# A graph block on one core: four tiles' statistics and the range check on ScalarE, warm-up products, edges turned later, aggregates in halves with a build between

## The chip, the core and the metric

The kernel runs on one core of a Trainium2 chip. The core has TensorE (PE in the profile; PEld is its weight load), VectorE (DVE), ScalarE (ACT), GpSimd (POOL) and SyncE (SP, which only issues DMA transfers here). The engines run their own instruction streams in order and meet through semaphores. The metric is the device time of the whole kernel in microseconds. The kernel before takes 130.95 us, the median of three runs from 129.99 to 131.89 us.

## The reference, cut to what matters

```python
# x: (1024, 512); src, dst, edge_weight: (33792,), sorted by dst
h = jnp.maximum(_layernorm(x, axis=-1), 0.0)
def gcn(h, W, b, act):
    support = h @ W
    msg = adj_vals[:, None] * support[src]
    agg = jax.ops.segment_sum(msg, dst, num_segments=N)
    return act(agg + b)
h = gcn(feat, W0, b0, jax.nn.relu)
h = gcn(h, W1, b1, lambda x: x)
pooled = jax.ops.segment_sum(h, graph_ids, num_segments=G) / counts   # graph_ids all zero
g = jax.nn.sigmoid(pooled)[graph_ids]
z = jax.nn.relu(g @ gW1 + gb1)
z = jax.nn.relu(z @ gW2 + gb2)
z = jax.nn.relu(z @ gW3 + gb3)
return x + z + (g @ gWs + gbs)
```

All nodes belong to graph 0, so everything behind the first `gcn` layer comes down to one row of 512 numbers.

## The kernel before, in words

**Support stage.** x is held as 8 tiles of 128 rows, `xn[:, m, :]`. A tile's mean and variance come from `statistics(m)` (one bn_stats) and `aggregates`/`means` on DVE for tiles 0 to 5, and from accumulating activations on ACT for the sums of tiles 0, 1, 6, 7 and the squares of 6, 7. Then ACT writes `h0` = relu(x - mean) (`normalise`, L647), PE transposes it into `ps_m` (`transpose_h0`, L830), ACT rounds it into `h0t_hi` (`h0t_out`, L653) and DVE takes the rest into `h0t_lo` (`h0t_low`, L337). W0 is split the same way: `w0_high` (ACT, L704) and `w0_low` (DVE, L330). PE makes the tile's support from three groups of four products of 512 columns (L836): high (`support_high`), low (`support_low`), and with `w0_lo` (`support_last`). ACT (`sup_high`, L658) and DVE (`sup_low`, L342) move it out of `ps_g[:, m % 2]`, scaled by `rstd`, as `sup_hi` and `sup_lo`. Since `ps_g` has two halves, `support_high(m)` waits until `sup_low(m - 2)` is done.

**Edges.** DVE counts from `dst_flat` where each of 128 windows of 8 nodes starts; POOL then gathers up to 384 edges for each window with three indirect DMAs (L281). DVE makes five rows of them (`edge_sources`, `edge_destinations`, `edge_weights`: `edge5`, which lies in `words`), PE transposes these (`transpose_edges`, L867), ACT spreads them into `pairs` (`edge_values`, L664 to L671). `range_check` (DVE, L392 to L398) with a one-column product of PE (L953) makes `flag`: 1 lets DVE, ACT and PE each take the fast branch, 0 a slow general one.

**Adjacency.** 16 halves h of 64 columns. For each, DVE writes `oh_lo` (`onehot_lo`, L405) and two parts of `words` (`weighted`, L450), from `factors` (L423 to L439, once for four halves); PE sums them up in 48 narrow products (`build`, L886). The buffers are two deep: `onehot_lo(h)` waits for `build(h - 2)`. ACT moves two halves to `at_hi` (`at_high`, L681); for tile 0 and 1 ACT also makes `at_lo`, after `take_high` of PE (L895); for the others DVE does (`at_low`, L464).

**Aggregates.** For each of 8 row tiles i PE runs 24 products of 512 columns in a row (`aggregate`, L903 to L905), after a `seed` from ACT; `build(2i+4)` and `build(2i+5)` follow on PE. `h1_out` (ACT) and a sum on DVE end in one row, which goes through W1, gW1, gW2, gW3 and gWs on PE (`row_layer`, L1016, biases by `row_bias`, L925); DVE adds it to x (L629) and SP writes the output.

All orders are written out by hand: an engine stands still at its next wait even where later work is ready.

Of the kernel before, what the change touches and what calls it, by code (L numbers as in the profile page):

```python
# [32 lines left out]
ALU = mybir.AluOpType  # L33
# [5 lines left out]
P = 128  # L39


def gnn_block(nc, x, src, dst, edge_weight, W0, b0, W1, b1, gW1, gb1, gW2, gb2, gW3, gb3, gWs, gbs, out):
# [33 lines left out]
    with ctx:  # L76
# [33 lines left out]
        in_range = sb("in_range", [P, 1], F16)  # L110
        d_ends = sb("d_ends", [P, 4])
# [26 lines left out]
        x_sums = sb("x_sums", [P, 2, 4])  # L138
# [54 lines left out]
        s_const, s_ident, s_ones, s_neg, s_iota = (sem(k) for k in ("s_const", "s_ident", "s_ones", "s_neg", "s_iota"))  # L193
# [58 lines left out]
        def _(pool):  # L252
# [11 lines left out]
            iota(iota_s[:, :, :], [[1, WIN], [0, 2]], 0, s_const)  # L264
            iota(iota_d[:, :, :], [[2, 2], [1, NE]], 0, s_const)
# [20 lines left out]
        def _(dve):  # L286
# [192 lines left out]
            statistics(0)  # L479
            dve.wait_ge(s_cnt, 1)  # L480
# [13 lines left out]
            statistics(1)  # L494
# [4 lines left out]
            aggregates(0)  # L499
            v.tensor_scalar(ntn[:, 0, 0:2], mv[:, 0:2, 1], EPS, None, ALU.add).then_inc(s_var, 1)  # L500
            weight_tops()
# [3 lines left out]
            h0t_low(0)  # L505
            for f in range(FT):
                w0_low(f)
            h0t_low(1)
            inverse_root(0)
            statistics(4)  # L510
            statistics(5)
            means(4)
            sup_low(0)
            h0t_low(2)
            weight_scale()
            edge_sources()
# [566 lines left out]
```

## Time and profile before

| what | value |
|---|---|
| median of 3 runs | 130.95 us (129.99 to 131.89) |
| the profiled execution's own time | 131.1 us |
| its span | 129.2 us |
| PE busy | 109.4 us, 85% |
| DVE busy | 103.1 us, 80% |
| ACT busy | 59.2 us, 46% |
| share of PE in the chain that ended last | 66% (DVE 23%) |
| mean granted clock of TensorE | 0.966 |

The span is the time from the first to the last instruction; 1.9 us of the execution lie around it. A row "start, us" gives an instruction's start and duration; the durations of neighbours overlap by their pipeline, so that the pitch from one start to the next is the price of an operation.

### The profile page before, as it was taken

To read this page: it belongs to the slowest core of one execution; us is meant where nothing else is said; L and a number is where in the kernel's file an instruction comes from. 1 tells how busy PE (TensorE), PEld (TensorE's weight loads), DVE (VectorE), ACT (ScalarE), POOL (GpSimd) and SP (SyncE) were. 2 spreads that over 40 slices of the span, in tenths; PEclk is the share of its full clock that TensorE was granted. 3 is DMA by queue.
4 is the path that set the end of the run, shared out by engine and by line. 5 is a ranking of instruction groups with operands and counts; after the bars stand their busy time and mean duration, and the time that the engine had idled before them with its cause. 6 is when DMAs were issued, how large, how long until landed. Compare 5 with 4: busy or idle time off the path is not lost.

```text
span 129.2 us, 3368 instructions
## 1 busy us (share of the span) xinstructions
PE 109.4 (85%) x1375; PEld 89.3 (69%) x1375; DVE 103.1 (80%) x199; ACT 59.2 (46%) x208; POOL 7.0 (5%) x27
## 2 busy tenths in 40 slices
PE   0269993999979988999999999999999999998300
PEld 0257773788857867888798887988879888576200
DVE  0999989957999999979999999999991488012590
ACT  5599378479430894258064460553605533200000
POOL 7208300000000000000000000000000000000000
PEclk9999998699999999999999999999999999999965
DMA  4999329995000007100000000000000000000097
GB/s 92 386 395 347 102 69 328 366 395 197 0 0 0 5 0 256 74 0 5 0 5 0 0 5 0 3 8 0 5 0 0 8 0 5 0 5 5 0 372 278
DMA packets 6219, 11.99 MB, mean 93 GB/s; under 512 B 421, under 2 KB 805, under 8 KB 6202
## 3 DMA queue, kind: packets, MB, share of 16 engines
q1 hardware_dynamic: 6010, 11.17, 24.0%
q0 software_dynamic: 192, 0.59, 1.5%
q8 instruction: 12, 0.20, 0.6%
q14 instruction: 5, 0.04, 0.1%
HBM read 9.66 MB, written 2.10 MB: 91 GB/s over the span
## 4 chain that ended last, share of the span: by engine, by line
PE 66%; DVE 23%; issue 3%; ACT 2%; DMA 2%; DVEq 1%
PE ps_a L886 13%; PE ps_g L903 12%; PE ps_g L905 12%; PE ps_g L904 12%; PE ps_g L836 9%; DVE oh_lo L405 4%; DVE words L450 4%; DVE xn L629 3%; PE ps_m L1016 2%; DVE h0t_lo L337 2%; DVE sup_lo L342 2%; DMA dst_flat<-in_dst_dram 2%; PE ps_m L830 1%; DVE below L310 1%; ACT h0t_hi L653 1%
## 5 line engine op out<-in xcount | busy, mean ns | idle before, releaser
L405 DVE TENSOR_TENSOR oh_lo<-iota,pairs 128x3072 f16<-128x3072 f16 x16 | 28.0, 1751 | 2.2 <-ACT pairs L671 1.0
L903 PE MATMUL ps_g<-sup_hi,at_hi 128*128 128x512 f32 x64 | 25.9, 404 | 0.0
L905 PE MATMUL ps_g<-sup_hi,at_lo 128*128 128x512 f32 x64 | 25.3, 396 | 0.0
L904 PE MATMUL ps_g<-sup_lo,at_hi 128*128 128x512 f32 x64 | 25.3, 395 | 0.0
L886 PEld LDWEIGHTS ps_a<-words,oh_lo 128*128 128x128 f16 x768 | 20.5, 96 | 3.5 <-issue 3.5
L886 PE MATMUL ps_a<-words,oh_lo 128*128 128x48 f16 (+1 forms) x768 | 21.4, 184 | 0.8 <-DVE words L450 0.8
L681 ACT ACTIVATE at_hi<-ps_a 128x128 fp32r<-128x128 f32 x64 | 16.7, 293 | 8.3 <-PE ps_a L886 8.3
L700 ACT ACTIVATE h<-ps_g,w_unscale 128x512 f32<-128x512 f32 x8 | 5.5, 688 | 24.4 <-PE ps_g L905 24.4
L450 DVE TENSOR_TENSOR words<-oh_se,w_de 128x1536 f16<-128x1536 f16 x16 | 15.2, 948 | 0.0
L681 ACT ACTIVATION_READ_ACCUMULATOR at_hi<-ps_a 128x1 f32 x64 | 14.4, 224 | 0.0
L905 PEld LDWEIGHTS ps_g<-sup_hi,at_lo 128*128 128x128 f32 x64 | 12.0, 188 | 2.9
L904 PEld LDWEIGHTS ps_g<-sup_lo,at_hi 128*128 128x128 f32 x64 | 12.0, 188 | 2.6
L903 PEld LDWEIGHTS ps_g<-sup_hi,at_hi 128*128 128x128 f32 x64 | 12.0, 188 | 2.6
L836 PE MATMUL ps_g<-w_hi,h0t_hi 128*128 128x512 f32 x32 | 11.7, 503 | 0.8 <-DVE sup_lo L342 0.7
L464 DVE TENSOR_TENSOR at_lo<-ps_a,at_hi 128x512 fp32r<-128x512 f32 x12 | 7.7, 680 | 4.6 <-ACT at_hi L681 4.6
L836 PE MATMUL ps_g<-w_hi,h0t_lo 128*128 128x512 f32 x32 | 9.4, 417 | 0.0
L836 PEld LDWEIGHTS ps_g<-w_hi,h0t_hi 128*128 128x128 f32 x32 | 7.1, 241 | 2.5 <-issue 1.3
L658 ACT ACTIVATE sup_hi<-ps_g,rstd 128x512 fp32r<-128x512 f32 x8 | 5.5, 686 | 7.1 <-PE ps_g L836 7.0
L836 PE MATMUL ps_g<-w_lo,h0t_hi 128*128 128x512 f32 x32 | 8.7, 394 | 0.0
L836 PEld LDWEIGHTS ps_g<-w_hi,h0t_lo 128*128 128x128 f32 x32 | 6.8, 213 | 1.6
L653 ACT ACTIVATE h0t_hi<-ps_m 128x512 fp32r<-128x512 f32 x8 | 4.7, 593 | 5.0 <-PE ps_m L830 4.9
L836 PEld LDWEIGHTS ps_g<-w_lo,h0t_hi 128*128 128x128 f32 x32 | 5.9, 188 | 1.3
(147 smaller groups left out, 135.0 us busy)
## 6 DMA issues: line engine op xcount, KB each, us to landing
w_gW<-in_L_gnn_gW_dram SPq DMA_DIRECT2D x3, 1024.0 KB, 5.3
xn<-in_x_dram SPq DMA_DIRECT2D x4, 512.0 KB, 6.8
out_dram<-xn SPq DMA_DIRECT2D x8, 256.0 KB, 2.4
w_W<-in_L_gnn_W_dram SPq DMA_DIRECT2D x2, 512.0 KB, 5.1
w_W<-in_L_gnn_W_dram SPq DMA_DIRECT2D x1, 1024.0 KB
w_W<-in_L_gnn_gWs_dram SPq DMA_DIRECT2D x1, 1024.0 KB, 13.1
b_sb<-in_L_gnn_b_dram SPq DMA_DIRECT2D x1, 256.0 KB, 8.2
dst_flat<-in_dst_dram SPq DMA_DIRECT2D x1, 132.0 KB, 2.2
```

The source lines that it names most:

```text
L405: v.tensor_tensor(oh_lo[:, b].rearrange("p c (k two) -> p c k two", two=2), in_pairs(iota_16[:, :]).broadcast_to([P, HC, P // 2, 2]), cols ...
L450: v.tensor_tensor(out, one[:, k, cols].unsqueeze(3).broadcast_to(shape), small[:, k, cols].rearrange("p c a (k two) -> p c (a k) two", two ...
L464: v.tensor_tensor(at_lo[:, par, :, d], ps_a[:, par, b, :].rearrange("p (s d) -> p s d", s=MT), at_hi[:, par, :, d].bitcast(F32), ALU.subtr ...
L653: a.activation(h0t_hi[:, m % 2, :], ps_m[:, m % 2, :], ACT.Copy).then_inc(s_h0thi, 1)
L658: a.activation(sup_hi[:, m, :], ps_g[:, m % 2, :], ACT.Copy, scale=rstd[:, m:m + 1]).then_inc(s_suphi, 1)
L681: a.activation(at_hi[:, par, s, :].rearrange("p (b d) -> p b d", b=2), ps_a[:, par].rearrange("p b (s d) -> p b s d", s=MT)[:, :, s], ACT. ...
L700: a.activation(h1[:, bass.ds(i, 1), :], ps_g[:, par:par + 1, :], ACT.Relu, scale=w_unscale[:, :]).then_inc(s_h1, 1)
L836: last = mm(ps_g[:, m % 2, :], h0t[:, m % 2, f * P:(f + 1) * P], w0[:, f, :], start=first and f == 0, stop=final and f == FT - 1)
L886: last = mm(keys[:, :, wdw, d0:d1], oh_lo[:, b, wdw * CH + c, :], moving[:, :, part * n:(part + 1) * n], start=wdw == c == part == 0, stop ...
L903: mm(o, at_hi[:, par, s, :], sup_hi[:, s, :], start=False, stop=False, skip_group_check=True)
L904: mm(o, at_hi[:, par, s, :], sup_lo[:, s, :], start=False, stop=False, skip_group_check=True)
L905: last = mm(o, at_lo[:, par, s, :], sup_hi[:, s, :], start=False, stop=s == MT - 1, skip_group_check=True)
```

## The change

- **Statistics.** DVE keeps tiles 0 to 3; ACT takes the sums and squares of tiles 4 to 7 (`add_up`, `mean_of`, `square`) in another order.
- **Range check.** Five instructions on DVE become three accumulating activations on ACT (`outside_range`), three one-column products on PE and one instruction on DVE. `bounds` is set by three memsets of POOL.
- **Warm-up products.** 26 products into an unused part of `ps_g` ahead of the window counts, 8 behind them and 6 behind the first transposes.
- **First two supports.** `support_high` of tiles 0 and 1 is run in two parts each, by halves of `w0_hi`; `h0t_out` stands between the `w0_high`s.
- **Orders.** DVE's `edge_sources` stands ahead of `sup_low(0)`; `weight_tops` and `w0_low` move; the first two one-hots, `factors(0)` and the first two `weighted` come ahead of the branch, and `flag` is made late. PE turns the edges later and forms the flag's column after tile 5.
- **Halves.** For i of 1 to 5 `build(2i+4)` stands between two halves of `aggregate(i)`. `build(1)` comes ahead of `support_last(6)`.
- **Tail.** The bias `gb3` is laid down ahead of the gW1 layer.

The core of the diff:

```diff
-                if m in (2, 3, 4, 5):
-                    act.wait_ge(s_mean, m // 2)
+                if m in (2, 3):
+                    act.wait_ge(s_mean, 1)
                 else:
-                    act.wait_ge(s_sums, 4 if m < 2 else 7)
+                    act.wait_ge(s_sums, {0: 4, 4: 7, 6: 10}[m - m % 2])
...
+            def add_up(m):
                 act.wait_ge(s_x[m // 2], 16)
+                a.activation(sup_hi[:, m, :], xn[:, m, :], ACT.Copy,
+                             accum_out=x_sums[:, 0, m:m + 1]).then_inc(s_sums, 1)
...
+            def square(m, before):
+                act.wait_ge(s_sums, before)
+                a.activation(sup_hi[:, m, :], xn[:, m, :], ACT.Square, bias=negm[:, m:m + 1],
+                             accum_out=x_sums[:, 1, m:m + 1]).then_inc(s_sums, 1)
+
+            def outside_range():
+                act.wait_ge(s_edge, 3)
+                act.wait_ge(s_bounds, CH)
+                slots = edge5[:, D_LO, :].rearrange("p (c e) -> p c e", c=CH)
+                for k in range(CH):
+                    last = a.activation(d_junk[:, k, :], slots[:, k, :], ACT.Relu, bias=bounds[:, k:k + 1],
+                                        scale=-1.0 if k else 1.0, accum_out=outside[:, k:k + 1])
+                last.then_inc(s_range, 1)
...
-            v.tensor_scalar(flag[:, :], ps_a[:, 1, 1, 0:1], float(P), None, ALU.is_ge).then_inc(s_flag, 1)
+            v.scalar_tensor_tensor(flag[:, :], ps_a[:, 1, 1, 0:1], 0.0, chk[:, 9:10], ALU.is_equal,
+                                   ALU.mult).then_inc(s_flag, 1)
+            weighted(1, 1)
...
             pe.wait_ge(s_const, NCONST)
+            keep_warm(ps_g[:, 1], 26)
...
             last.then_inc(s_cnt, 1)
+            keep_warm(ps_g[:, 1], 8)
...
+            keep_warm(ps_g[:, 1], 6)
+            for part in (range(0, 2), range(2, FT)):
+                for m in range(2):
+                    support_high(m, part)
...
+            for k in range(CH):
+                last = mm(ps_a[:, 1, 1, 0:1], ones_32[:, :], outside[:, k:k + 1], start=k == 0, stop=k == CH - 1)
+            last.then_inc(s_okcnt, 1)
...
-                    aggregate(i, i % 2)
+                    aggregate(i, i % 2, range(0, MT // 2))
+                    if 0 < i < NG - 2:
+                        build(2 * i + 4)
+                    aggregate(i, i % 2, range(MT // 2, MT))
                     if i + 1 < SUB:
                         take_high(2 * i + 2)
                         take_high(2 * i + 3)
+                    if i == 0:
+                        build(4)
                     if i + 2 < NG:
-                        build(2 * i + 4)
                         build(2 * i + 5)
...
+            pe.wait_ge(s_turn, 1)
+            row_bias(ps_m[:, 1, 0:P], b_sb["gb3"][:, :], ones_32[0:1, 0:Q])
             row_layer(ps_g[:, 0, 0:P], 1, w_sb["gW1"])
             pe.wait_ge(s_gws, 16)
             row_layer(ps_a[:, 0, 0, 0:P], 1, w_gWs)
-            pe.wait_ge(s_turn, 1)
-            row_bias(ps_m[:, 1, 0:P], b_sb["gb3"][:, :], ones_32[0:1, 0:Q])
             row_layer(ps_m[:, 0, 0:P], 2, w_sb["gW2"])
```

**DVE behind `inverse_root(0)`.** In the kernel before, VectorE goes on from the last step of `inverse_root(0)` (the first row) with the statistics of tiles 4 and 5, then `sup_low(0)` and `h0t_low(2)`, the weight scale and `edge_sources` (the three rows on `words`):

```order
L353 TENSOR_TENSOR rstd<-rstd,ntn 128x2
L316 BN_STATS stats<-xn 128x6 x2
L321 BN_AGGR mv<-stats 128x2 x2
L326 TENSOR_SCALAR negm<-mv 128x2
L342 SCALAR_TENSOR_TENSOR sup_lo<-ps_g,rstd,sup_hi 128x512
L337 TENSOR_TENSOR h0t_lo<-ps_m,h0t_hi 128x512
L363 TENSOR_REDUCE w_top<-ps_a 128x1
```

In the changed kernel the same place on VectorE reads:

```order
L357 TENSOR_TENSOR rstd<-rstd,ntn 128x2
L341 TENSOR_TENSOR h0t_lo<-ps_m,h0t_hi 128x512
L376 TENSOR_SCALAR words<-words 128x384
L377 SCALAR_TENSOR_TENSOR words<-words 128x384
L379 CAST words<-words 128x384
L346 SCALAR_TENSOR_TENSOR sup_lo<-ps_g,rstd,sup_hi 128x512
L367 TENSOR_REDUCE w_top<-ps_a 128x1
```

The three rows of statistics are gone, `h0t_low(2)` comes first, and `edge_sources` has moved ahead of `sup_low(0)`.

**ACT from the last `w0_high`.** In the kernel before, ScalarE goes from the last two `w0_high` to `root(0)`, `h0t_out(1)`, tiles 2 and 3 of `normalise`, the sums of tiles 6 and 7, and then `h0t_out(2)` and `sup_high(0)`:

```order
L704 ACTIVATE w_hi<-w_W 128x512 x2
L638 ACTIVATE std<-ntn 128x2
L653 ACTIVATE h0t_hi<-ps_m 128x512
L647 ACTIVATE h<-xn,negm 128x512 x2
L709 ACTIVATE sup_hi,x_sums<-xn 128x512 x2
L712 ACTIVATE negm<-x_sums 128x2
L653 ACTIVATE h0t_hi<-ps_m 128x512
L658 ACTIVATE sup_hi<-ps_g,rstd 128x512
```

In the changed kernel ScalarE has, behind the last two `w0_high` (the first row), two groups of sums on both sides of tiles 2 and 3, and four squares behind `sup_high(0)`:

```order
L696 ACTIVATE w_hi<-w_W 128x512 x2
L700 ACTIVATE sup_hi,x_sums<-xn 128x512 x2
L705 ACTIVATE negm<-x_sums 128x2
L639 ACTIVATE h<-xn,negm 128x512
L630 ACTIVATE std<-ntn 128x2
L639 ACTIVATE h<-xn,negm 128x512
L700 ACTIVATE sup_hi,x_sums<-xn 128x512 x2
L705 ACTIVATE negm<-x_sums 128x2
L645 ACTIVATE h0t_hi<-ps_m 128x512
L650 ACTIVATE sup_hi<-ps_g,rstd 128x512
L709 ACTIVATE sup_hi,x_sums<-xn,negm 128x512 x4
```

`h0t_out(1)` has moved ahead of these rows, one more pair of sums stands ahead of `h0t_out(2)`, and the number of squares has gone from two to four.

## Rows read from the trace of the kernel before

**Rows 1.** Windows: length, busy by engine (PE, PEld, DVE, ACT, POOL), clock, DMA.
```profile
58.77:66.94 8.17, 8.17 (x126) 6.90 (x122) 8.14 (x17) 3.56 (x18) 0.00 (x0) 1.00 0.01 2
```

**Rows 2.** The chain that ended last, one tile of the loop: start, us, what.
```profile
56.42 2.46 PE ps_a L886 x96
58.88 0.33 PE ps_g L903
...
64.58 2.48 PE ps_a L886 x96
```

**Rows 3.** Timeline of DVE, start to branch: start, us, operation [idle before <-releaser].
```profile
15.78 1.28 DVE L316 BATCH_NORM_STATS2 stats<-xn 128x6 f32<-128x512 f32 x2
...
18.11 0.75 DVE L342 SCALAR_TENSOR_TENSOR sup_lo<-ps_g,rstd,sup_hi 128x512 fp32r<-128x512 f32 x1 [0.56 <-ACT sup_hi L658]
...
24.16 0.28 DVE L392 TENSOR_REDUCE d_ends<-words 128x1 f32<-128x128 f16 x1
...
25.26 0.18 DVE L348 RECIPROCAL rstd<-std 128x6 f32<-128x6 f32 x1
...
27.33 0.69 DVE L337 TENSOR_TENSOR h0t_lo<-ps_m,h0t_hi 128x512 fp32r<-128x512 f32 x1 [1.08 <-ACT h0t_hi L653]
...
29.78 1.76 DVE L405 TENSOR_TENSOR oh_lo<-iota,pairs 128x3072 f16<-128x3072 f16 x1 [1.04 <-ACT pairs L671]
```

**Rows 4.** Timeline of DVE, the end of the head and the loop.
```profile
46.79 0.75 DVE L342 SCALAR_TENSOR_TENSOR sup_lo<-ps_g,rstd,sup_hi 128x512 fp32r<-128x512 f32 x1
47.46 0.95 DVE L450 TENSOR_TENSOR words<-oh_se,w_de 128x1536 f16<-128x1536 f16 x1
...
48.66 0.68 DVE L423 TENSOR_TENSOR oh_se<-iota_s,pairs 128x1024 f16<-128x1024 f16 x1
...
57.70 1.76 DVE L405 TENSOR_TENSOR oh_lo<-iota,pairs 128x3072 f16<-128x3072 f16 x1 [0.94 <-PE ps_a L886]
...
69.79 1.74 DVE L405 TENSOR_TENSOR oh_lo<-iota,pairs 128x3072 f16<-128x3072 f16 x1
```

**Rows 5.** Timeline of PE, the head: start, us, operation [idle before <-releaser].
```profile
10.71 3.75 PE L836 MATMUL ps_g<-w_hi,h0t_hi 128*128 128x512 f32 x8 [0.15 <-ACT w_hi L704]
14.26 1.24 PE L836 MATMUL ps_g<-w_hi,h0t_lo 128*128 128x512 f32 x4
...
21.32 0.80 PE L867 MATMUL ps_a<-ident,words 128*128 128x128 f16 x6 [2.18 <-DVE words L373]
...
50.13 0.47 PE L903 MATMUL ps_g<-sup_hi,at_hi 128*128 128x512 f32 x1
```

**Rows 6.** Timeline of PE, one tile of the support stage from its first group on.
```profile
30.22 1.18 PE L836 MATMUL ps_g<-w_hi,h0t_hi 128*128 128x512 f32 x4
...
33.43 1.17 PE L836 MATMUL ps_g<-w_hi,h0t_hi 128*128 128x512 f32 x4
```

**Rows 7.** Timeline of ACT, 10 to 20 us: start, us, operation.
```profile
10.56 0.59 ACT L653 ACTIVATE h0t_hi<-ps_m 128x512 fp32r<-128x512 f32 x1
11.44 1.33 ACT L647 ACTIVATE h<-xn,negm 128x512 f32<-128x512 f32 x2 [0.29 <-DVE negm L326]
12.68 0.61 ACT L709 ACTIVATE sup_hi<-xn 128x512 fp32r<-128x512 f32 x1
...
14.03 0.20 ACT L712 ACTIVATE negm<-x_sums 128x2 f32<-128x2 f32 x1
...
18.58 0.71 ACT L718 ACTIVATE sup_hi<-xn,negm 128x512 fp32r<-128x512 f32 x1
```

**Rows 8.** Windows on PE: length, PE busy, granted clock, DMA share, GB/s.
```profile
22.00:23.00 1.00, 1.00 (x5) 0.50 0.79 248
...
25.00:25.50 0.50, 0.50 (x4) 1.00 1.18 422
```

**Rows 9.** The chain that ended last, in the tail.
```profile
114.97 1.08 PE ps_g L1016 x32
...
116.93 0.35 PE ps_m L925 x8
```

More of the change, by code:

```diff
@@ L479, in _ @@
             statistics(0)
+            statistics(1)
             dve.wait_ge(s_cnt, 1)
@@ L492, in _ @@
             link(v.tensor_scalar(chk[:, 8:9], cnt[:, 0, 0:1], float(BLK), float(E), ALU.mult, ALU.min))
-            statistics(1)
+            aggregates(0)
             dve.wait_ge(s_okcnt, 1)
@@ L497, in _ @@
             v.tensor_tensor(start[:, :], chk[:, 8:9], chk[:, 9:10], ALU.mult).then_inc(s_start, 1)
-            aggregates(0)
             v.tensor_scalar(ntn[:, 0, 0:2], mv[:, 0:2, 1], EPS, None, ALU.add).then_inc(s_var, 1)
-            weight_tops()
+            w0_low(0)
+            h0t_low(0)
             statistics(2)
@@ L577, in _ @@
                 dve.wait_ge(s_gen_v, 4)
-                for m in range(3, MT):
+                for m in range(5, MT):
                     if m + 2 < MT:
@@ L731, in _ @@
             w0_high(0)
+            h0t_out(0)
             w0_high(1)
-            h0t_out(0)
+            h0t_out(1)
             act.wait_ge(s_w0b, 16)
@@ L784, in _ @@
             with act.Else():
+                sup_high(6)
                 sup_high(7)
@@ L807, in _, with keep_warm @@
             mm = nc.tensor.matmul
+            def keep_warm(bank, n):
+                for _ in range(n):
+                    mm(bank[:, D // 2:D // 2 + P], ones_16[:, :], iota_16[:, :], start=True, stop=True)
             pe.wait_ge(s_const, NCONST)
+            keep_warm(ps_g[:, 1], 26)
             for a in range(2):
@@ L832, in transpose_h0, with products @@
                 last.then_inc(s_h0tp, 1)
-            def products(m, h0t, w0, first=False, final=False):
-                for f in range(FT):
+            def products(m, h0t, w0, first=False, final=False, part=range(FT)):
+                for f in part:
                     last = mm(ps_g[:, m % 2, :], h0t[:, m % 2, f * P:(f + 1) * P], w0[:, f, :],
@@ L838, in products, with support_high @@
                 return last
-            def support_high(m):
+            def support_high(m, part=range(FT)):
                 pe.wait_ge(s_h0thi, m + 1)
                 if m == 0:
-                    pe.wait_ge(s_w0hi, FT)
+                    pe.wait_ge(s_w0hi, part[-1] + 1)
                 if m >= 2:
                     pe.wait_ge(s_suplo, m - 1)
-                products(m, h0t_hi, w0_hi, first=True)
+                products(m, h0t_hi, w0_hi, first=True, part=part)
             def support_low(m):
@@ L897, in take_high, with aggregate @@
                    skip_group_check=True).then_inc(s_taken, 1)
-            def aggregate(i, par):
+            def aggregate(i, par, part=range(MT)):
                 pe.wait_ge(s_seed, i + 1)
                 o = ps_g[:, par, :]
-                for s in range(MT):
+                for s in part:
                     mm(o, at_hi[:, par, s, :], sup_hi[:, s, :], start=False, stop=False, skip_group_check=True)
@@ L906, in aggregate @@
                               skip_group_check=True)
-                last.then_inc(s_agg, 1)
+                if part[-1] == MT - 1:
+                    last.then_inc(s_agg, 1)
             def general_build(h, par, b, i, reused):
```

167 lines of the change are left out of this document (78 added, 89 removed).

## The prediction

> **What bounds the kernel now.** I first read the chain that ended last, to see which engine the end hangs on and from when. From the first aggregate product at 50.13 [rows 5] to the last at about 111.0 it is PE alone. One tile of that loop starts at 58.88 and the next builds at 64.58: 24 products in 5.70 us, of which the first takes 0.33, so that the others take (5.70 - 0.33) / 23 = 0.233 each; the two builds take 2.48 [rows 2]. The window of that tile shows PE busy for all of its 8.17 us at a granted clock of 1.00, and DVE busy for 8.14 of it, ACT for 3.56 [rows 1]. So the loop of about 61 us is PE's, with DVE close behind, and nothing in it becomes shorter unless PE's own work does. Behind it lies a tail of short dependent layers and the output; ahead of it the head, 50 us.
>
> In the head I read the timelines of DVE, PE and ACT. From 15.78 on DVE stands still for only 0.56, 1.08 and 1.04 us [rows 3]; then it works on until it has the last words that build(3) waits for, at 48.66, and PE begins the aggregates 1.47 us later [rows 4, 5]. So the length of the head is DVE's list of work plus its waits. The third wait, 1.04 us, carries ACT's name, but onehot_lo(0) needs only the first edge row, spread long before; what lies there is DVE's load of the flag and its branch. That cost stays.
>
> **The change part by part, against the span of 129.2 us and the execution's own 131.1 us** (the median of the runs is 130.95, nearly the same).
>
> *Statistics of tiles 4 and 5.* On DVE they reach from 15.78 to where the idle time ahead of 18.11 begins, 18.11 - 0.56 = 17.55: 1.77 us go. *Range check:* 24.16 to 25.26, 1.10 us go; its one new instruction takes the place of the old flag instruction [rows 3]. Together 2.87 us less for DVE. The orders let DVE fill its two true waits with a neighbour's work (0.56 and 1.08): up to 1.64 us more. The sum is 4.51.
>
> *What DVE waits for anew.* Its work up to the end of inverse_root(0) is the same set in another order, so it arrives there at 15.78 again, now with h0t_low(2) as the next thing. This needs h0t_out(2) of ACT. ACT is through all four w0_high and two h0t_out at 10.56 + 0.59 = 11.15, and the same six stand first in the changed order. Then come two groups of sums (12.68 to 14.03 + 0.20: 1.55 us each) and tiles 2 and 3 of normalise (11.44 to 12.68: 1.24) [rows 7], about 0.1 for the root and 0.59 for h0t_out: 11.15 + 3.10 + 1.24 + 0.10 + 0.59 = 16.2, with handovers 16.4 to 16.5. New wait: 0.7 us (bounds: 0, since ACT's order could run dense, to 1.5, one further group of sums). Next, ACT does four squares (0.70 each, 18.58 and its neighbour) where it did two, before h0t_out(3) and sup_high(1); they end near 20, and DVE has 5 us of its own work from 16.5 on, edge_sources to h0t_low(3), so they cost nothing. Without that cover they would cost 1.4. Behind inverse_root(1), near 23.5, DVE wants the first edge row, which ACT has ready about 0.2 later. Later handovers of sup_high to sup_low look covered by the one-hots, 1.67 us each; since none of the rows of before shows this order, I allow 0.3 for them (0 to 1.1, the longest such wait before, at 27.33 [rows 3]). New waits: 0.7 + 0.2 + 0.3 = 1.2.
>
> *Order at the end of the head.* sup_low(7), a pitch of 47.46 - 46.79 = 0.67, stood ahead of weighted(3) and now stands behind it [rows 4]. build(3) takes about 1.24 (half of 2.48), so sup_low(7) is hidden behind it: 0.67 gained. The aggregates thus start 4.51 - 1.2 + 0.67 = 4.0 us earlier, at 46.1.
>
> *Can PE follow?* A tile of the support stage costs PE 33.43 - 30.22 = 3.21 us [rows 6]. sup_low(0) ends on DVE at about 18.9 (16.5 plus h0t_low, edge_sources and itself, about 2.4), and then PE starts tile 2. Six tiles (two without their transposes, 0.35 less each) are 18.6, three builds 3.7, the edges' 15 transposes near 0.9, and about 1 for takes, bias and flag products: 24.2. PE is free at 43.1 to 43.9 and build(3)'s words come at about 44.8. PE has only about 1 us to spare here, which is the weak point of the sum.
>
> *Warm-up products.* The first eight support products start every (14.26 - 10.71) / 8 = 0.444 us against 0.233 later: TensorE was at the lower of its two levels, 1.2 GHz, after a start with few and thin products. (The clock column still reads 1.00 there; the pitch tells the level.) At 2.4 GHz they would take 8 x 0.211 = 1.7 us less. But in the new order the last group of tile 0 waits for w0_low(3) of DVE and tile 2 for ACT's sums, both later than the products even if these are slow; so I count 0 for the warm-up itself, with a bound of 0.5 lost if the transposes ahead of ACT's work stay at the low level. The Trainium skill, page "TensorE: Matmul & The Clock Gate", Part 1, says that the throttled state is the default and that activity releases it. By this rule alone one would book the 1.7 us as a gain; the trace agrees on the state of these products, but not on the gain, since other engines set the time there.
>
> *Edges turned later.* Before, PE waited 2.18 us for the edges [rows 5], after which the granted clock fell to 0.50 (at 22 to 23 us) and was back at 1.00 by 25 us [rows 8]. In the new order PE's gap is the one ahead of tile 2, from about 17.5 to 18.9, 1.5 us and so shorter than the one that was followed by the drop. I take no drop. All of this lies ahead of DVE's end of the head, so it has no term of its own.
>
> *Halves.* A change from builds to aggregates costs the first product 0.33 - 0.233 = 0.1 us [rows 2]. Five tiles get one more such change: +0.5 (bounds 0 to 0.7). What the split could bring, earlier one-hots (DVE waited 0.94 at 57.70 for a build [rows 4]), is worth nothing while PE is the bound. It asks for words sooner, though: with aggregates from 50.13, build(8) would stand at 50.13 + 8.75 + 8.27 + 2.9 = 70.05 and its words are ready at 69.79 [rows 4]: 0.26 in hand.
>
> *Tail.* The gb3 bias, 0.35, leaves the place behind the gWs layer; ahead of the gW1 layer it mostly fills PE's wait for the transposed row [rows 9], pushing gW1 back by about 0.2: -0.1.
>
> Sum: 131.1 - 4.0 + 0.5 - 0.1 = **127.5 us**.
>
> **Rivals.** *A. The head gives only part.* For: PE and DVE are within 1 us of each other from 19 us on, and sup_high, sup_low and the next support_high form a ring through three engines; one late member at each of five tiles (tiles 3 to 7), 0.4 each, is 2.0 us. Against: in the trace of before such waits added up to only 1.6. Time: 129.5.
>
> *B. The head gives more.* The new wait at h0t_low(2) and the handovers vanish (1.0 us), and the split costs nothing (0.5): 126.0.
>
> *C. The clock falls in the gap ahead of tile 2.* Then about eight products take 0.211 us more, 1.7 us; about 1 us of it is slack: 128.3 to 129.2. For: the clock did fall after the 2.18 us gap. Against: this gap is shorter, with dense products ahead of it.
>
> *D. DVE cannot keep the words ahead of the middle of the aggregates.* build(8) and build(12) have some 0.3 us in hand; PE would then wait at each of the five middles, up to 0.3 each: 129.0. Against: DVE needs 16.2 us for two tiles, PE 16.5 with the added switches.
>
> *E. Slower than before: the clock falls in the loop,* at the cut aggregates, where PE now switches twice as often between wide products and narrow builds. A half of 12 products at the low level costs 12 x 0.211 = 2.5 us. From two such halves on the gain of 3.6 is gone; with three of five it is 127.5 + 7.6 = 135.1. Against: the windows hold 1.00 with one switch each way per tile [rows 1], and PE never waits there. The same page of the Trainium skill, section "A second HAM failure mode: psum-queue depth-cycling", tells of a kernel whose clock swung as PE paused often between groups of products; no run here shows it so far.
>
> That the change does not do what it says is part of A: for the warm-up it is what I expect.
>
> **How the numbers follow.** My forecast 0.56 (its own range 126.5 to 128.5), A 0.17, B 0.10, C 0.06, D 0.07, E 0.04. The range for 8 in 10 runs from 125.8 (B and a little) to 129.7 (A, C and D included); some 0.03 lie below, E and the worst of A above. A measurement of this kernel can tell about 2% from no change: faster means below 128.3. Of the forecast 0.48 lies there (0.08 lies between 128.3 and 128.5), B 0.10, C, D and A together 0.07: 0.65. Slower is E, 0.04. Within 2%: 0.31.
>
> **What would show it.** DVE's row of tiles 4 and 5's statistics and the five of the range check gone, and the last words of the fourth half ready near 44.8. The first aggregate near 46.1; a start above 47 speaks for A or C (the clock row tells which). Tiles 1 to 5 of the loop at 8.27 us each and not 8.17; more, with PE idle ahead of a build, is D; a clock below 1.00 there is E. First support products at a 0.23 pitch with sup_low(0) no earlier for it means that the warm-up brings nothing. I am wrong if DVE shows more than 1.2 us of new waits between 16 and 45 us, or if DVE's branch, now at about 36 us, costs much more than 1.04.

## The result, and the profile after

The changed kernel takes 126.94 us (median of 4 runs, 126.85 to 127.63); the kernel before takes 131.20 us beside it (4 runs, 129.99 to 131.89). The ratio is 0.9696, with a 95% interval of 0.9614 to 0.9778: 3.0% faster. The forecast was 127.5 us, the range 125.8 to 129.7. Ratios here and below leave out a kernel's runs that lie more than 1.5% above its fastest.

The spans of the two profiled executions, 129.2 and 125.2 us, split into three stretches:

| stretch | before | after | gained | forecast |
|---|---|---|---|---|
| start to the first aggregate product | 50.13 | 46.81 | 3.3 | 4.0 |
| from there to the first product of the tail | 60.83 | 60.55 | 0.3 | -0.5 |
| from there to the end | 18.24 | 17.84 | 0.4 | 0.1 |
| span | 129.2 | 125.2 | 4.0 | 3.6 |

The total is close, but each of the three terms is off by 0.3 to 0.8 us.

The timeline of VectorE (DVE) in the changed kernel shows where it stands still; the columns are start, duration, operation, and the idle time ahead of it with its releaser. These rows answer to [rows 3] and [rows 4]:

```profile
9.97 0.69 DVE L341 TENSOR_TENSOR h0t_lo<-ps_m,h0t_hi 128x512 fp32r<-128x512 f32 x1 [0.44 <-ACT h0t_hi L645]
...
16.91 0.69 DVE L341 TENSOR_TENSOR h0t_lo<-ps_m,h0t_hi 128x512 fp32r<-128x512 f32 x1 [0.66 <-ACT h0t_hi L645]
...
35.64 0.42 DVE L442 TENSOR_TENSOR words<-oh_sl,w_dl 128x512 f16<-128x512 f16 x1
35.98 0.75 DVE L346 SCALAR_TENSOR_TENSOR sup_lo<-ps_g,rstd,sup_hi 128x512 fp32r<-128x512 f32 x1
...
37.78 1.76 DVE L397 TENSOR_TENSOR oh_lo<-iota,pairs 128x3072 f16<-128x3072 f16 x1 [0.46 <-PE ps_a L898]
...
41.80 0.75 DVE L346 SCALAR_TENSOR_TENSOR sup_lo<-ps_g,rstd,sup_hi 128x512 fp32r<-128x512 f32 x1 [1.06 <-ACT sup_hi L650]
...
46.00 0.68 DVE L415 TENSOR_TENSOR oh_se<-iota_s,pairs 128x1024 f16<-128x1024 f16 x1
```

The wait of 0.66 ahead of h0t_low(2) is the one that was forecast (0.7). Two are new to the forecast's sum: 0.46 ahead of onehot_lo(2), which waits for build(0), and 1.06 ahead of sup_low(6). And one is missing: between weighted(1) and sup_low(5), at 35.98, lies the branch that cost 1.04 us before, and now DVE does not stop there at all. The wait of 0.44 ahead of h0t_low(0) is new too. The last words that build(3) waits for are ready near 45.3 (0.66 us, a sup_low, ahead of the row at 46.00), where the forecast had 44.8.

PE's timeline of the head, for [rows 5] and [rows 6]:

```profile
2.08 2.96 PE L823 MATMUL ps_g<-iota,ones 128*128 128x128 f16 x26 [2.08 <-POOL iota_d L256]
...
6.24 1.01 PE L823 MATMUL ps_g<-iota,ones 128*128 128x128 f16 x8
...
8.21 1.94 PE L842 MATMUL ps_m<-ident,h 128*128 128x128 f32 x8
...
10.59 3.31 PE L848 MATMUL ps_g<-w_hi,h0t_hi 128*128 128x512 f32 x8
13.74 1.09 PE L848 MATMUL ps_g<-w_hi,h0t_lo 128*128 128x512 f32 x4
...
19.54 1.16 PE L848 MATMUL ps_g<-w_hi,h0t_hi 128*128 128x512 f32 x4 [0.87 <-DVE sup_lo L346]
...
33.70 0.83 PE L981 MATMUL ps_a<-outside,ones 128*128 128x1 f32 x6 [0.16 <-ACT d_junk L717]
34.39 1.17 PE L848 MATMUL ps_g<-w_hi,h0t_hi 128*128 128x512 f32 x4
...
45.57 1.39 PE L898 MATMUL ps_a<-words,oh_lo 128*128 128x48 f16 x48 [0.81 <-DVE words L442]
46.81 0.48 PE L915 MATMUL ps_g<-sup_hi,at_hi 128*128 128x512 f32 x1
```

From 19.54, where tile 2 starts, to the take-outs and the bias near 44.7 PE stands still only for the 0.16 us at 33.70. The range check on ScalarE reads, in its timeline,

```profile
32.39 0.39 ACT L717 ACTIVATE d_junk<-words,bounds 128x128 f16<-128x128 f16 x1
...
33.17 0.39 ACT L717 ACTIVATE d_junk<-words,bounds 128x128 f16<-128x128 f16 x1
33.55 0.67 ACT L650 ACTIVATE sup_hi<-ps_g,rstd 128x512 fp32r<-128x512 f32 x1
```

so three activations take 1.16 us. The flag product that waits for them is six instructions and holds the next group back by 0.69 us (33.70 to 34.39), where the forecast's "about 1" for takes, bias and flag products leaves some 0.2, since the takes cost 0.46 and the bias 0.35. And the first eight support products still take 3.15 us from start to start of the next group, where 8 x 0.233 would be 1.9: in this profile the 40 warm-up products ahead did not bring all of them to 2.4 GHz. The granted clock does stay up later, at the place of [rows 8]: the windows read 1.00 throughout (columns as in [rows 1]: length, busy of PE, PEld, DVE, ACT, POOL, clock, DMA):

```profile
18.00:20.00 2.00, 1.13 (x5) 0.66 (x5) 1.90 (x6) 2.00 (x7) 0.00 (x0) 1.00 0.34 81
20.00:22.00 2.00, 2.00 (x15) 1.54 (x14) 1.93 (x8) 1.49 (x6) 0.00 (x0) 1.00 1.04 406
22.00:24.00 2.00, 2.00 (x18) 1.66 (x18) 1.82 (x8) 2.00 (x5) 0.00 (x0) 1.00 0.87 273
```

In the loop, PE's timeline in the changed kernel around a half aggregate and a build:

```profile
58.28 1.39 PE L898 MATMUL ps_a<-words,oh_lo 128*128 128x48 f16 x48
59.52 0.47 PE L915 MATMUL ps_g<-sup_hi,at_hi 128*128 128x512 f32 x1
59.84 0.39 PE L916 MATMUL ps_g<-sup_lo,at_hi 128*128 128x512 f32 x1
60.06 0.39 PE L917 MATMUL ps_g<-sup_hi,at_lo 128*128 128x512 f32 x1
```

The first product behind a build takes 0.32 (59.52 to 59.84), close to the 0.33 of [rows 2]; the later ones come 0.228 apart on average over the loop and not 0.233. That is the surprise of this profile.

Ahead of build(8) DVE's last words end at 66.43, and PE, whose last product began at 66.20, starts the build 0.33 later and not 0.23:

```profile
66.01 0.42 DVE L442 TENSOR_TENSOR words<-oh_sl,w_dl 128x512 f16<-128x512 f16 x1
```

```profile
66.20 0.39 PE L917 MATMUL ps_g<-sup_hi,at_lo 128*128 128x512 f32 x1
66.53 1.39 PE L898 MATMUL ps_a<-words,oh_lo 128*128 128x48 f16 x48
```

So PE loses 0.10 us there. It loses 0.15 more between build(4) and build(5), where one product starts 0.175 us behind the one before it and the words of build(5) end at 54.10. The idle column shows neither, because the durations of neighbours overlap.

The tail, from PE's timeline, for [rows 9]:

```profile
110.89 0.64 PE L938 MATMUL ps_m<-b_gb,ones 1*32 1x128 f32 x16
111.46 1.08 PE L1043 MATMUL ps_g<-w_gW,rep 128*32 128x128 f32 x32
112.36 1.06 PE L1043 MATMUL ps_a<-w_W,rep 128*32 128x128 f32 x32
113.24 1.08 PE L1043 MATMUL ps_m<-w_gW,rep 128*32 128x128 f32 x32
```

Both biases now stand in one row of 16, 0.57 us long, and the gW2 layer follows the gWs layer without a gap.

### The profile page after: what moved, and what is told of

The parts are those of the page before. It is cut to its first block, busy times and chain, and to the rows that moved or that the text cites. A ratio compares the mean times of both kernels' runs of the same rounds, so it can differ in the third digit from the quotient of the medians.

```text
span 125.2 us, 3468 instructions
## 1 busy us (share of the span) xinstructions
PE 111.0 (89%) x1420; PEld 91.5 (73%) x1420; DVE 100.4 (80%) x189; ACT 62.2 (50%) x223; POOL 7.3 (6%) x30
## 4 chain that ended last, share of the span: by engine, by line
PE 71%; DVE 12%; ACT 9%; issue 2%; DMA 2%; DVEq 0%; ACTq 0%
PE ps_a L898 15%; PE ps_g L915 13%; PE ps_g L917 12%; PE ps_g L916 12%; PE ps_g L848 9%; DVE xn L621 3%; PE ps_m L1043 2%; ACT sup_hi L700 2%; PE ps_m L842 2%; ACT at_hi L673 2%; DMA dst_flat<-in_dst_dram 2%; DVE oh_lo L397 1%; ACT h0t_hi L645 1%; DVE below L314 1%; ACT w_hi L696 1%
## 5 line engine op out<-in xcount | busy, mean ns | idle before, releaser
L898 PE MATMUL ps_a<-words,oh_lo 128*128 128x48 f16 (+1 forms) x768 | 22.2, 184 | 0.8 <-DVE words L442 0.8
L848 PE MATMUL ps_g<-w_hi,h0t_hi 128*128 128x512 f32 x32 | 10.0, 446 | 0.9 <-DVE sup_lo L346 0.9
L848 PE MATMUL ps_g<-w_hi,h0t_lo 128*128 128x512 f32 x32 | 8.9, 400 | 0.0
L848 PEld LDWEIGHTS ps_g<-w_hi,h0t_hi 128*128 128x128 f32 x32 | 6.6, 217 | 2.7 <-issue 1.4
L346 DVE SCALAR_TENSOR_TENSOR sup_lo<-ps_g,rstd,sup_hi 128x512 fp32r<-128x512 f32 x8 | 6.0, 746 | 1.1 <-ACT sup_hi L650 1.1
L442 DVE TENSOR_TENSOR words<-oh_sl,w_dl 128x512 f16<-128x512 f16 x16 | 6.7, 421 | 0.0
L823 PE MATMUL ps_g<-iota,ones 128*128 128x128 f16 x40 | 4.8, 312 | 2.1 <-POOL iota_d L256 2.1
L848 PEld LDWEIGHTS ps_g<-w_hi,h0t_lo 128*128 128x128 f32 x32 | 5.8, 188 | 1.1
```

The source lines that it names most:

```text
L346: v.scalar_tensor_tensor(sup_lo[:, m, :], ps_g[:, m % 2, :], rstd[:, m:m + 1], sup_hi[:, m, :].bitcast(F32), ALU.mult, ALU.subtract).then_ ...
L442: v.tensor_tensor(out, one[:, k, cols].unsqueeze(3).broadcast_to(shape), small[:, k, cols].rearrange("p c a (k two) -> p c (a k) two", two ...
L823: mm(bank[:, D // 2:D // 2 + P], ones_16[:, :], iota_16[:, :], start=True, stop=True)
L848: last = mm(ps_g[:, m % 2, :], h0t[:, m % 2, f * P:(f + 1) * P], w0[:, f, :], start=first and f == 0, stop=final and f == FT - 1)
L898: last = mm(keys[:, :, wdw, d0:d1], oh_lo[:, b, wdw * CH + c, :], moving[:, :, part * n:(part + 1) * n], start=wdw == c == part == 0, stop ...
```

## The experiments

Each kernel was timed in rounds beside the kernel before on the same chip. "First" is the start of the first aggregate product in the kernel's profile, "loop" the time from there to the first product of the tail. The first four kernels were timed on one chip, the next four on another and the last four on a third; the kernel before took 131.57, 130.72 and 131.34 us on them, so between these groups only the ratios compare.

| kernel | us, median | ratio to before, 95% interval | first | loop | span |
|---|---|---|---|---|---|
| changed, once more | 126.94 | 0.9679 (0.9634 to 0.9724) | 46.4 | 60.55 | 124.8 |
| without warm-up | 127.14 | 0.9690 (0.9641 to 0.9738) | 47.0 | 60.57 | 125.5 |
| whole aggregates | 126.20 | 0.9618 (0.9573 to 0.9662) | 47.1 | 59.82 | 124.8 |
| bias back | 127.53 | 0.9718 (0.9674 to 0.9763) | 46.8 | 60.55 | 125.6 |
| sup_low(6) later | 126.20 | 0.9644 (0.9602 to 0.9686) | 46.0 | 60.65 | 124.5 |
| extra work on DVE | 128.01 | 0.9774 (0.9726 to 0.9821) | 48.4 | 60.53 | 126.8 |
| extra work on PE | 128.09 | 0.9799 (0.9753 to 0.9844) | 47.8 | 60.53 | 126.2 |
| first transposes earlier | 126.56 | 0.9680 (0.9635 to 0.9724) | 45.7 | 60.53 | 124.1 |
| before, changed addresses | 130.43 | 0.9950 (0.9912 to 0.9988) | 51.0 | 59.65 | 128.9 |
| before, 32 bytes | 130.46 | 0.9882 (0.9811 to 0.9953) | 50.5 | 59.65 | 128.3 |
| changed, 32 bytes | 127.68 | 0.9709 (0.9666 to 0.9753) | 47.1 | 61.21 | 126.1 |
| three edits together | 125.52 | 0.9554 (0.9513 to 0.9595) | 45.3 | 60.03 | 123.2 |

**The reference of the first group.** The changed kernel itself, unedited.

> The changed kernel once more, on the chip of the next three, so that they are compared with it: 127.0 us, first aggregate product near 46.8, and 0.227 to 0.233 us from one product to the next.

It gave the 126.94 us and the two pitches as expected. Its first aggregate product is at 46.4, 0.4 earlier than in the profile above. The eight first transposes took 1.43 us here and not 1.94, and tile 2 then began at 19.17 and not at 19.54. Here TensorE was at the higher level early: the eight products behind the counts took 0.61 us and not the 1.01 of the profile above. But the granted clock fell back at 8.8 us, during the transposes. The first row is PE's timeline, the two behind it windows of PE (stretch, length, PE busy, clock, DMA share, GB/s):

```profile
6.22 0.61 PE L823 MATMUL ps_g<-iota,ones 128*128 128x128 f16 x8
```

```profile
9.00:10.00 1.00, 1.00 (x9) 0.50 1.06 406
13.00:14.00 1.00, 1.00 (x6) 1.00 0.59 212
```

Ahead of the drop PE had been idle for 1.29 us, waiting for in_order, and had then begun the transposes. The first eight support products fell mostly into the lower level and took 2.86 us.

**Without the warm-up products.**

```diff
-            keep_warm(ps_g[:, 1], 26)
...
-            keep_warm(ps_g[:, 1], 8)
...
-            keep_warm(ps_g[:, 1], 6)
```

> The changed kernel without its 40 warm-up products. Theory: other engines set the time up to the product groups of tile 2, and the clock rises late even with them, so that little is lost: 127.0 to 127.4 us, with the first eight products all 0.43 us apart and more of the following ones too. Rival: the warm-up is what brings the head forward; without it ScalarE's transposed tiles and the support groups come 0.8 us or more later: 127.8 to 128.5.

127.14 against 126.94 us: what 40 products bring, taken over the runs, is too little to be told from nothing here. PE's timeline of this kernel shows the first transposes and the first eight support products:

```profile
8.29 1.94 PE L840 MATMUL ps_m<-ident,h 128*128 128x128 f32 x8
10.67 3.43 PE L846 MATMUL ps_g<-w_hi,h0t_hi 128*128 128x512 f32 x8 [0.44 <-ACT w_hi L696]
13.94 1.09 PE L846 MATMUL ps_g<-w_hi,h0t_lo 128*128 128x512 f32 x4
```

From 10.67 to 13.94 are 3.27 us, against 3.15 with the warm-up; tile 2 begins at 19.75 against 19.54. The theory holds as far as the whole time goes: tile 2 comes only 0.2 later. The expectation that all eight would be 0.43 us apart does not: some were at the higher level.

**Whole aggregates.**

```diff
-                    aggregate(i, i % 2, range(0, MT // 2))
-                    if 0 < i < NG - 2:
-                        build(2 * i + 4)
-                    aggregate(i, i % 2, range(MT // 2, MT))
+                    aggregate(i, i % 2)
...
-                    if i == 0:
-                        build(4)
                     if i + 2 < NG:
+                        build(2 * i + 4)
                         build(2 * i + 5)
```

> The changed kernel with whole aggregates again, both builds behind them. Theory (that of the prediction): a switch costs 0.1 us, five fewer give 0.5 us: 126.5. Rival 1: the split itself makes the products start closer (0.2275 us instead of 0.2335, 192 products, 1.15 us), so that whole aggregates cost 0.6 us more: 127.6. Rival 2: the earlier builds give VectorE time that the loop needs, and PE waits for words here: idle time of PE ahead of the builds, over 127.5.

The loop is 59.82 us against 60.55 and the whole 126.20 against 126.94: the split costs 0.7 us, 0.15 for each of the five added switches. Of the parts tried it is the one that does harm. About 0.4 of it is the start behind a build, 0.31 us where products inside a row take 0.228, 0.1 is the wait ahead of build(8), which is gone here, and 0.1 the pitch inside the rows, 0.2282 against 0.2276 on average. PE waits for no words ahead of these pairs of builds, so DVE did not need the earlier builds. And the loop of this kernel, whose order of products is that of the kernel before, is still 1.0 us shorter than the 60.83 there: the closer products do not come from the split.

**The bias put back.**

```diff
-            pe.wait_ge(s_turn, 1)
-            row_bias(ps_m[:, 1, 0:P], b_sb["gb3"][:, :], ones_32[0:1, 0:Q])
             row_layer(ps_g[:, 0, 0:P], 1, w_sb["gW1"])
             pe.wait_ge(s_gws, 16)
             row_layer(ps_a[:, 0, 0, 0:P], 1, w_gWs)
+            pe.wait_ge(s_turn, 1)
+            row_bias(ps_m[:, 1, 0:P], b_sb["gb3"][:, :], ones_32[0:1, 0:Q])
```

> The changed kernel with the gb3 bias behind the gWs layer again. Theory of the prediction: 0.1 us slower, 127.1. Rival, from the two traces: the bias fits into PE's wait for the transposed row as a whole and its 0.35 us comes back: 127.4, with 2.2 us from the start of the gW1 layer to that of the gW2 layer instead of 1.8.

127.53 against 126.94, and in PE's timeline of this kernel the gW2 layer starts 2.23 us behind the gW1 layer, against 1.78:

```profile
111.40 1.08 PE L1043 MATMUL ps_g<-w_gW,rep 128*32 128x128 f32 x32
112.30 1.06 PE L1043 MATMUL ps_a<-w_W,rep 128*32 128x128 f32 x32
113.28 0.42 PE L938 MATMUL ps_m<-b_gb,ones 1*32 1x128 f32 x8
113.63 1.08 PE L1043 MATMUL ps_m<-w_gW,rep 128*32 128x128 f32 x32
```

The row from the gb2 bias (110.89 with it, 110.92 without) to the gW1 layer is only 0.57 - 0.48 = 0.09 longer with the second bias in it. The rival is right, and the forecast's 0.1 too small by 0.3.

**sup_low(6) behind the fourth one-hot.**

```diff
-                sup_low(6)
                 onehot_lo(3, 1, True)
+                sup_low(6)
                 weighted(3, 1)
```

> The changed kernel with sup_low(6) behind onehot_lo(3) on VectorE. Theory: the 1.06 us for which VectorE waits there for ScalarE is a true wait on the path to the last words, so the words of the fourth half come about 1.0 us earlier, PE waits less than 0.2 ahead of build(3) and the first aggregate is at about 45.9: 126.1 us. Rival: PE is not ready earlier, or sup_low(6) late holds up the seed or the take-out: 126.8 to 127.2.

The ratio is 0.9644 against 0.9679 of the changed kernel, 0.35% or 0.5 us better, with intervals that still overlap. The profile is clearer: the first aggregate is at 46.0, 0.8 earlier than in the profile above at the same start of tile 2 (19.55). DVE's wait of 1.06 is gone, and so is PE's of 0.81 ahead of build(3):

```profile
44.36 0.42 PE L938 MATMUL ps_m<-b_b,node_count 1*32 1x128 f32 x8
44.71 1.39 PE L898 MATMUL ps_a<-words,oh_lo 128*128 128x48 f16 x48
45.95 0.47 PE L915 MATMUL ps_g<-sup_hi,at_hi 128*128 128x512 f32 x1
```

The wait was on the path, and PE is now the later one: that is why not all of the 1.06 came. The loop gives 0.1 back (60.65): the aggregates now start further ahead of DVE's words, and between build(4) and build(5) one product starts 0.39 us behind the one before it, against 0.19 in the reference.

**Who sets the head: extra work on DVE, extra work on PE.** Two bn_stats of tiles 0 and 1, whose result nobody reads, ahead of onehot_lo(1):

```diff
+            statistics(0)
+            statistics(1)
             onehot_lo(1, 1, False)
             sup_low(3)
```

> The changed kernel with two more bn_stats of VectorE (1.2 us of work whose result nobody reads) ahead of its second one-hot. If VectorE's list of work sets the head, as the prediction had it, 1.2 us come on top: 128.2. If PE does since tile 2, and VectorE only has waits to lose (0.46 and 1.06 us), it is 0 to 0.4: 127.0 to 127.4.

And the transposes of tile 5 made four times over:

```diff
-                for f in range(FT):
+                for f in list(range(FT)) * (4 if m == 5 else 1):
```

> The changed kernel with the transposes of tile 5 made four times over before they are handed on (12 more, 1.0 to 1.2 us of PE in the middle of the head). If PE sets the head from tile 2 on, about 1.1 us come on top: 128.1. If VectorE does, PE's 0.8 us of waiting ahead of build(3) takes most of it: 127.0 to 127.4.

Both cost about what was put in, or a little more (by the ratios, 0.9774 and 0.9799 against 0.9679, 1.2 and 1.6 us). With 1.2 us on DVE the whole is 128.01 and the first aggregate at 48.4; of these 1.6 us 0.6 were there already at tile 2, which began at 20.15 and not 19.54, and 1.0 comes behind it. With 1.3 us more on PE (24.37 to 26.03 where it was 0.35) the whole is 128.09 and the first aggregate at 47.8, 1.4 later than in the reference, which began tile 2 at the same 19.17. So neither engine alone sets the head. PE's timeline with the extra work on DVE shows the ring: the four products of tile 5 now wait for sup_low(3), which the extra work pushed back,

```profile
29.43 1.07 PE L850 MATMUL ps_g<-w_lo,h0t_hi 128*128 128x512 f32 x4
31.28 1.18 PE L850 MATMUL ps_g<-w_hi,h0t_hi 128*128 128x512 f32 x4 [0.79 <-DVE sup_lo L346]
```

and with the extra work on PE it is DVE that waits, for ScalarE's sup_high(3) behind the late products:

```profile
29.41 0.75 DVE L346 SCALAR_TENSOR_TENSOR sup_lo<-ps_g,rstd,sup_hi 128x512 fp32r<-128x512 f32 x1 [1.09 <-ACT sup_hi L650]
```

In the changed kernel neither wait is there: the handovers just fit, with little in hand for either engine. DVE's later waits of 0.46 and 1.06 did not take up the delay either, since they hang on the same ring and moved with it (with the extra work on PE they are 0.46 and 1.07).

**The first transposes ahead of the product on in_order.**

```diff
-            pe.wait_ge(s_ok, 1)
-            mm(ps_a[:, 0, 1, 0:1], ones_16[:, :], in_order[:, :], start=True, stop=True).then_inc(s_okcnt, 1)
...
             transpose_h0(0)
+            pe.wait_ge(s_ok, 1)
+            mm(ps_a[:, 0, 1, 0:1], ones_16[:, :], in_order[:, :], start=True, stop=True).then_inc(s_okcnt, 1)
             transpose_h0(1)
```

> The changed kernel with the product on in_order behind the transposes of tile 0 and not ahead of them. Theory: these transposes stand behind that product for 1.2 us, for which ScalarE is idle; without it ScalarE's row of work up to h0t_out(2), then sup_low(0) and PE's tile 2 come earlier, by 0.5 to 0.9 us, as VectorE waits 0.44 and 0.66 there; tile 2 starts at 18.7 to 19.0, and if PE sets the head from there on the whole gains as much: 126.2 to 126.5. Rival: the later start of the gather or the counts on VectorE take it back: 126.9 to 127.1.

Tile 2 begins at 18.47 and the first aggregate comes at 45.7, each 1.1 us earlier than in the profile above, in one profile each. The median, 126.56 us (125.92 to 126.96), is on another chip's rounds and its ratio is that of the changed kernel: what this edit brings alone is not settled by the times, between 0 and 1.1 us. That tile 2 follows the first transposes through ScalarE's list is seen in the profiles: h0t_out(0) starts at 9.34 in the profile above, 8.88 in the reference and 8.45 here, tile 2 at 19.54, 19.17 and 18.47. Part of this can be the clock, which was at the higher level for the first support products here (four in 1.23 us at 9.77).

**Addresses.** The changed kernel has 768 bytes of new scratch and 32 more of x_sums ahead of the operands. In the kernel before, sup_hi and sup_lo start in each partition at a multiple of 64 bytes; in the changed one they start 32 bytes behind one. (at_hi and at_lo start 32 bytes behind one in every kernel here.) Two paddings of the kernel before:

```diff
         d_ends = sb("d_ends", [P, 4])
+        pad = sb("pad", [P, 192])
...
-        x_sums = sb("x_sums", [P, 2, 4])
+        x_sums = sb("x_sums", [P, 2, 8])
```

> The kernel before with 768 and 32 bytes of unused SBUF put in, so that sup_hi, at_hi and all that lies behind stand at the changed kernel's addresses; nothing else is changed. Theory: the closer products of the loop (0.2275 us apart in place of 0.2335) come from these addresses, since they are there with whole aggregates too; 192 of them make the loop 1.0 us shorter, 59.85 from 60.86 us: 1.0 us faster than before. Rival: they come from the chip or the run, and the loop stays at 60.9 us: no change.

and with the second of the two edits alone,

> The kernel before with only 32 unused bytes ahead of h0t_hi, sup_hi and sup_lo, which then start 32 bytes behind a multiple of 64 and not on one; at_hi and words keep their place. If the start of the operands sup_hi and sup_lo within 64 bytes is what counts, the loop is 59.9 us as in the kernel with the whole layout; if it is another address (at_hi, words) or none, 60.9 us.

and the changed kernel with its operands moved on by 32 bytes:

```diff
         x_sums = sb("x_sums", [P, 2, MT])
+        pad = sb("pad", [P, 8])
```

> The changed kernel with 32 unused bytes behind x_sums, so that sup_hi and sup_lo start on a multiple of 64 again. By the address theory the products of the loop are 0.2335 us apart again, the loop takes 61.6 us instead of 60.55 and the whole 128.0. By the rival nothing changes: 126.9.

The loop follows the address each time: 60.83 us before, 59.65 with either padding; 60.55 in the changed kernel, 61.21 with its operands back on a multiple of 64. In the kernel before that is 1.2 us, in the changed one only 0.7, and the 61.6 expected for it was not reached. On average over the loop its products went from 0.2282 to 0.2327 us apart, which is 0.75 us for 168 of them, and PE's two waits for words shrank by 0.1. So what the split costs depends on the addresses too: 0.4 us on a multiple of 64 (61.21 against 60.83), 0.7 off it (60.55 against 59.82); the first pair differs in more than the split, so its 0.4 is an estimate. PE's timeline of the kernel before with the 32 bytes alone, and then of the changed kernel with 32 more:

```profile
104.59 0.39 PE L903 MATMUL ps_g<-sup_hi,at_hi 128*128 128x512 f32 x1
104.82 0.39 PE L904 MATMUL ps_g<-sup_lo,at_hi 128*128 128x512 f32 x1
105.04 0.39 PE L905 MATMUL ps_g<-sup_hi,at_lo 128*128 128x512 f32 x1
105.27 0.39 PE L903 MATMUL ps_g<-sup_hi,at_hi 128*128 128x512 f32 x1
```

```profile
104.67 0.40 PE L916 MATMUL ps_g<-sup_hi,at_hi 128*128 128x512 f32 x1
104.91 0.39 PE L917 MATMUL ps_g<-sup_lo,at_hi 128*128 128x512 f32 x1
105.14 0.40 PE L918 MATMUL ps_g<-sup_hi,at_lo 128*128 128x512 f32 x1
105.37 0.39 PE L916 MATMUL ps_g<-sup_hi,at_hi 128*128 128x512 f32 x1
```

0.227 us apart there, 0.233 here. For the whole kernel the 32 bytes gave a ratio of 0.9882 (0.9811 to 0.9953) over four runs, while the medians of all runs, 130.46 and 131.34, are 0.7% apart. The other padded kernel gained 0.5%: in its profile the head was 0.9 us longer, as the step to the higher level came later (its first group of tile 0's low products, at 14.26, still took 1.7 us), so that in the profiles the two paddings differ by the head and not by the loop. The 768 bytes add nothing to the loop. x_sums also stands ahead of h0t_hi, so the small support groups moved along; which of the moved operands carries the 6 ns, and whether their own start counts or its distance from that of at_hi, was not tried.

**A version that beats both.** Whole aggregates, sup_low(6) later and the first transposes earlier, together:

> The changed kernel with whole aggregates, sup_low(6) behind the fourth one-hot and the first transposes ahead of the in_order product, all three at once. The single gains were 0.7, 0.8 and 0.4 to 1.1 us; they lie in the loop, at the end and at the start of the head, so they should add up: 125.0 us. If the head's ring takes back one of the two head edits: 125.7.

125.52 us, ratio 0.9554 (0.9513 to 0.9595), 1.4 us less than the changed kernel (1.6 by the ratios). The first aggregate is at 45.3 and the loop 60.03 us. The hoped-for sum was 125.0, the other expectation 125.7. In this profile PE waits 0.60 for ScalarE's tile 2 ahead of its third transposes (at 13.64) and tile 2 begins at 18.91 and not at 18.47, so the early edit gave only part. What took it back is a transfer: the sums of tile 4, which the change put ahead of tiles 2 and 3 of normalise, wait for x.

```profile
11.41 0.63 ACT L700 ACTIVATE sup_hi<-xn 128x512 fp32r<-128x512 f32 x1 [0.60 <-DMA xn<-in_x_dram]
```

The changed kernel with 32 more bytes has the same wait, 0.71 us, the reference of the first group 0.16. TensorE was at the higher level from the eight warm-up products on in this profile (0.61 us for them, 0.63 for four transposes), and tile 2 was still later than with the early transposes alone.

## Why the prediction was right, and where its steps were not

**The head, 4.0 forecast, 3.3 measured (3.3 and 3.7 in the two profiles of the changed kernel).** That DVE's shorter list and its filled waits would carry the head forward is shown by the trace (waits of 0.56 and 1.08 gone, 0.66 new) and, for the length of the list, by the run with 1.2 us put back, which cost about 1.0 behind tile 2. The term for the new waits, 0.7 + 0.2 + 0.3 = 1.2, was less than half of what came, 2.6. Of these 2.2 lie between 16 and 45 us, and more than 1.2 there was the prediction's own sign of being wrong. By parts: 0.66 was right; the 0.2 for the first edge row did not show; the allowance of 0.3 for later handovers stood against 0.46 + 1.06 = 1.52, which is rival A's mechanism, late members of the ring, at two places; and 0.44 more fell ahead of h0t_low(0), behind transposes that waited for the later in_order product. On the other side the step "the branch costs 1.04 and stays" was wrong: it costs 0 where the flag is written 1.2 us earlier and weighted(1) stands between. The waits take 1.4 more than forecast and the branch gives 1.04 back, so the near fit of the head is in part luck; this leaves 0.3 of the 0.7 that was not traced. The section "Can PE follow?" named the weak point rightly, 1 us to spare, but it is less than that: the flag product costs 0.69 and not some 0.2, and the two runs with extra work show that a delay on either engine in the middle of the head goes through almost whole. No run took the statistics, the range check or the later branch back alone, so how the 3.3 us divide among them is read from the trace and not tried.

**The warm-up, 0 forecast,** is right as a sum: 126.94 with it, 127.14 without. The reasons given fit less well. The last group of tile 0 did not wait for w0_low(3): in the profile above PE was busy throughout ahead of it. And the case that was counted only as a bound, transposes left at the lower level, is what that profile shows (1.94 us for eight). Of the eight profiles of this early order, three had the higher level from the eight products at 6.2 us on (0.61 us for them, not 1.01) and quicker transposes (1.08 to 1.56 us), and in all three the granted clock read 0.50 again from about 9 us on, so that the first support products were slow once more. In two of them tile 2 began 0.4 us earlier; in the third ScalarE's 0.71 us wait for x took it back. The Trainium skill, page "TensorE: Matmul & The Clock Gate", Part 1, says that the number of slow products varies from run to run of one kernel; the traces agree: the first eight support products took from 2.5 to 3.5 us in the eight profiles with the same orders up to there.

**The clock behind tile 1.** The forecast had no drop, since the gap would be shorter than 2.18 us. It was 0.87 us by the idle column, and the granted clock stayed at 1.00. The outcome was right, but the reason, a gap shorter than one that was followed by a drop, does not carry: in the reference profile the clock fell to 0.50 at 8.8 us behind a gap of only 1.29. Rivals C and E did not happen.

**The loop, 0.5 lost by forecast, 0.3 gained by measure.** The step on the switches was right in kind; the five cost 0.7 at the new addresses and 0.4 at the old ones, for a forecast of 0.5. What was missing is a term that no row of before could show: an address. With whole aggregates it gives 1.0 to 1.2 us back (60.83 to 59.82 and 59.65), so the change's loop is -0.7 + 1.0 = 0.3 shorter. Tiles 1 to 5 take 8.15 us each and not 8.27, but for one of 8.24 with the wait ahead of build(8). Rival D came only in small: build(8), named by the forecast with 0.26 in hand, cost PE 0.10, and build(5) 0.15; no other middle waited.

**The tail, 0.1 forecast, 0.4 measured.** The step that was mis-sized is the push-back of gW1 by 0.2: two biases in a row cost 0.57 where one and the wait cost 0.48, so only 0.09 was lost against 0.35 saved.

Summed up, the mechanism of the largest term, DVE's shorter list, held, while its new waits and the branch were mis-sized in opposite ways and its size came out 0.7 too large; that the total still fell within 0.6 us of the measured one owes 0.8 us to the loop, whose cause the prediction did not know.

## What to carry to other kernels

Where three engines hand a double buffer round in a ring, an engine's list of work is not the bound alone: put a known delay on each engine in turn, and if both come through whole, look for the waits in which one engine stands at a hand-written position while its next work is ready. Here moving one instruction past such a wait brought the aggregates 0.8 us forward in the profile (0.35% by the ratios, with intervals that overlap). When work is moved forward, look up when its input lands: a gain of the head ended here at the transfer of x. And before crediting an edit with a change of pitch in a loop that it left alone, pad the old kernel to the new addresses.

## What the runs showed of the hardware that was not expected

- Products of 512 columns in the fp32r format start 0.233 us apart on average when their operands sup_hi and sup_lo start on a multiple of 64 bytes, and 0.2275 to 0.228 apart when they start 32 bytes behind one; moving the operands changed it in both directions, in three padded kernels. Why is open.
- DVE's load of a flag and its branch cost 1.04 us right behind the instruction that writes the flag, and nothing visible with 1.2 us of other work between. That the load ran ahead under that work is argued from the rows, not tried.
- TensorE's granted clock can fall soon after a warm-up: in the reference profile eight products at 6.22 us took 0.61 us (1.01 in the profile above), and at 8.8 us the clock fell to 0.50, behind an idle gap of 1.29 us. Early on the column alone does not tell the level: it reads 1.00 at 6.24 us in the profile above, where the pitch is that of 1.2 GHz.
- An accumulating activation over 128 columns of fp16 takes 0.39 us from start to start, and three one-column products in fp32 are six instructions and 0.69 us on PE.
